# Node layers as pipelines over tiles, and the first norm and chunk maps placed after the first scatter's ranks

### Which function is being tuned?

```python
# Chebyshev layer, twice; prop(h) = norm * segment_sum((h * norm)[src], dst)
X1 = -re_norm * prop(X0) + X0 * (re_norm - 1.0)
X2 = -2.0 * re_norm * prop(X1) + X1 * 2.0 * (re_norm - 1.0) - X0
h = relu(concat([X0, X1, X2], 1) @ W.T + b)
# attention: both projections of h, by node
fs, fd = x @ Wsrc.T + bsrc, x @ Wdst.T + bdst
...
# spline network, first layer: the input is 1, so a node's sums of basis weights (125) meet the weights
h = elu(spline_conv(ones, row, col, basis, idx, stn1_w, stn1_b))   # divided by max(out-degree, 1)
```

### What was edited?

The first norm's operations and the chunk maps leave the first two phases. They are put into the phase of the first scatter, on DVE behind the last ranks, with their stores on SP. x is loaded last. `first_layer` replaces the linear layer, the scaling and the ELU of the spline network's first layer: 20 groups of five tiles pass PE, DVE and ACT. `chebyshev_layer` replaces update, linear layer, scaling and store; the update runs in five pieces of 20 tiles, the layer in 25 groups of four, and the store in five pieces. The second time it also takes in the attention's projection. The staging copy of each group is gone: PE turns `cat` directly. The diff, cut:

```diff
@@ -145,23 +145,19 @@
-def load_edges(nc, g, e, src, dst, attr, x_in, x, h, sq, h_out):
+def load_edges(nc, g, e, src, dst, attr, x_in, x):
-        mean, var = ph.sb("mean", [LO, NT]), ph.sb("var", [LO, NT])
-        att_loaded, x_loaded, normed, h_stored = (ph.sem(s) for s in ("att_loaded", "x_loaded", "normed", "h_stored"))
+        att_loaded, x_loaded = ph.sem("att_loaded"), ph.sem("x_loaded")
-                of = x_in.rearrange("(p c) f -> p c f", p=LO)
-                for lo, hi in NODE_PARTS:
-                    sp.dma_start(x[lo:hi, :, :], of[lo:hi, :, :]).then_inc(x_loaded, 16)
...
-                sp.wait_ge(normed, 1)
-                to = h_out.rearrange("(p c) f -> p c f", p=LO)
+                of = x_in.rearrange("(p c) f -> p c f", p=LO)
-                    sp.dma_start(to[lo:hi, :, :], h[lo:hi, :, :]).then_inc(h_stored, 16)
-                sp.wait_ge(h_stored, 32)
+                    sp.dma_start(x[lo:hi, :, :], of[lo:hi, :, :]).then_inc(x_loaded, 16)
+                sp.wait_ge(x_loaded, 32)
...
-
-            @block.vector
-            def _(dve):
-                dve.wait_ge(x_loaded, 32)
-
-            norm_relu(nc, g, ph, block, x, h, sq, mean[:, :], var[:, :], normed)
@@ -387,16 +376,14 @@
-def tile_starts(nc, g, ph, block, e, starts, maps):
+def tile_starts(nc, g, ph, block, e, starts, cend):
-    total, cend, same = ph.sb("total", [P, NT]), ph.sb("cend", [P, NT]), ph.sb("eq", [P, NT])
-    bm = ph.sb("bm", [P, NC // P])
-    bmi = [ph.sb(f"bmi{k}", [P, NC // P], I32) for k in range(2)]
-    masks, steps_s, mapped, stored = (ph.sem(s) for s in ("masks", "steps", "mapped", "stored"))
+    total = ph.sb("total", [P, NT])
+    masks, steps_s = ph.sem("masks"), ph.sem("steps")
@@ -417,9 +404,7 @@
-            bucket_starts(nc, steps, total[:, :], cend[:, :], starts[:, k, :])
-            chunk_map(nc, g, steps, cend[:, :], same[:, :], NT, bm)
-            nc.vector.tensor_copy(bmi[k][:, :], bm[:, :]).then_inc(mapped, 1)
+            bucket_starts(nc, steps, total[:, :], cend[:, k, :], starts[:, k, :])
@@ -429,13 +414,30 @@
+def tile_maps(nc, g, ph, block, cend, maps, mapped):
+    same, bm = ph.sb("eq", [P, NT]), ph.sb("bm", [P, NC // P])
+    bmi = [ph.sb(f"bmi{k}", [P, NC // P], I32) for k in range(2)]
+    counted, steps_s, stored = ph.sem("counted"), ph.sem("steps"), ph.sem("stored")
+    @block.vector
+    def _(dve):
+        steps = Steps(dve, steps_s)
+        for k in range(2):
+            chunk_map(nc, g, steps, cend[:, k, :], same[:, :], NT, bm)
+            nc.vector.tensor_copy(bmi[k][:, :], bm[:, :]).then_inc(counted, 1)
+            dve.wait_ge(counted, k + 1)
     @block.sync
     def _(sp):
         with nc.allow_non_contiguous_dma("a map of chunks, one word each"):
             for k in range(2):
-                sp.wait_ge(mapped, k + 1)
+                sp.wait_ge(counted, k + 1)
                 sp.dma_start(maps[k].rearrange("(g p) -> p g", p=P), bmi[k][:, :]).then_inc(stored, 16)
         sp.wait_ge(stored, 32)
+        sp.sem_inc(mapped, 1)
@@ -1255,6 +1257,195 @@
+def first_layer(nc, g, name, bt, w, bias, y):
+    T = 5
+    groups = NT // T
+    wide = [LO, T, HID]
+    with Phase(nc, name) as ph:
+        py = [ph.ps(f"py{b}", [LO, T, HID + 1]) for b in range(2)]
+        low = [ph.sb(f"low{b}", wide) for b in range(2)]
+        made, read, lowered, done, steps_s, steps_a = (
+            ph.sem(s) for s in ("made", "read", "lowered", "done", "steps", "steps_a"))
+        with nc.Block() as block:
+            @block.tensor
+            def _(pe):
+                for n in range(groups):
+                    wait(pe, read, n - 1)
+                    for c in range(T):
+                        last = nc.tensor.matmul(py[n % 2][:, c, :], bt[:, n * T + c, :], w, start=True, stop=True)
+                    last.then_inc(made, 1)
+            @block.vector
+            def _(dve):
+                steps = Steps(dve, steps_s)
+                def scaled(n):
+                    ts, p = slice(n * T, (n + 1) * T), py[n % 2]
+                    dve.wait_ge(made, n + 1)
+                    steps(nc.vector.tensor_scalar(g.rdeg[:, ts], p[:, :, HID], 1.0, None, ALU.max))
+                    steps(nc.vector.reciprocal(g.rdeg[:, ts], g.rdeg[:, ts]))
+                    nc.vector.tensor_tensor(y[:, ts, :], p[:, :, 0:HID], bc(g.rdeg[:, ts], 2, wide), ALU.mult
+                                            ).then_inc(read, 1)
+                    dve.wait_ge(read, n + 1)
+                    nc.vector.tensor_tensor(y[:, ts, :], y[:, ts, :], bc(bias, 1, wide), ALU.add
+                                            ).then_inc(lowered, 1)
+                def finished(n):
+                    ts = slice(n * T, (n + 1) * T)
+                    dve.wait_ge(done, n + 1)
+                    dve.wait_ge(lowered, n + 1)
+                    steps(nc.vector.scalar_tensor_tensor(out=y[:, ts, :], in0=y[:, ts, :], scalar=0.0,
+                                                         in1=low[n % 2][:, :, :], op0=ALU.max, op1=ALU.add))
+                for n in range(groups):
+                    scaled(n)
+                    if n:
+                        finished(n - 1)
+                finished(groups - 1)
+            @block.scalar
+            def _(act):
+                steps = Steps(act, steps_a)
+                for n in range(groups):
+                    l = low[n % 2][:, :, :]
+                    act.wait_ge(lowered, n + 1)
+                    wait(act, steps_s, 2 * n + n - 1)
+                    steps(nc.scalar.activation(l, y[:, n * T:(n + 1) * T, :], ACT.Relu, scale=-1.0))
+                    steps(nc.scalar.activation(l, l, ACT.Exp, scale=-1.0))
+                    nc.scalar.activation(l, l, ACT.Copy, bias=-1.0).then_inc(done, 1)
+def chebyshev_layer(nc, g, name, acc, cat, w, bias, out, table, more=None):
+    T = 4
+    groups = NT // T
+    PIECE = 5
+    D3 = 3 * D
+    with Phase(nc, name) as ph:
+        xt = [ph.sb(f"xt{b}", [D3, T, LO]) for b in range(2)]
+        ys = ph.sb("ys", [LO, T, D])
+        pt = [ph.ps(f"pt{b}", [D3, T, LO]) for b in range(2)]
+        py = [ph.ps(f"py{b}", [LO, T, D]) for b in range(2)]
+        updated, turned, kept, made, read, steps_s, filled, stored = (
+            ph.sem(s) for s in ("updated", "turned", "kept", "made", "read", "steps", "filled", "stored"))
+        if more:
+            w2, bias2, second = more
+            xr = [ph.sb(f"xr{b}", [LO, T, D]) for b in range(2)]
+            xt2 = [ph.sb(f"xt2{b}", [D, T, LO]) for b in range(2)]
+            pt2 = [ph.ps(f"pt2{b}", [D, T, LO]) for b in range(2)]
+            py2 = [ph.ps(f"py2{b}", [LO, T, 2 * D]) for b in range(2)]
+            turned2, kept2, made2, related = (ph.sem(s) for s in ("turned2", "kept2", "made2", "related"))
+        tail = 3 if more else 1
+        with nc.Block() as block:
+            @block.tensor
+            def _(pe):
+                for n in range(groups + tail):
+                    if n < groups:
+                        pe.wait_ge(updated, n // PIECE + 1)
+                        wait(pe, kept, n - 1)
+                        for c in range(T):
+                            last = nc.tensor.transpose(pt[n % 2][:, c, :], cat[:, n * T + c, :], g.ident[0:LO, 0:LO])
+                        last.then_inc(turned, 1)
+                    m = n - 1
+                    if 0 <= m < groups:
+                        pe.wait_ge(kept, m + 1)
+                        wait(pe, read, m - 1)
+                        for c in range(T):
+                            last = nc.tensor.matmul(py[m % 2][:, c, :], xt[m % 2][:, c, :], w, start=True, stop=True)
+                        last.then_inc(made, 1)
+                    m = n - 2
+                    if more and 0 <= m < groups:
+                        pe.wait_ge(related, m + 1)
+                        wait(pe, kept2, m - 1)
+                        for c in range(T):
+                            last = nc.tensor.transpose(pt2[m % 2][:, c, :], xr[m % 2][:, c, :], g.ident[0:LO, 0:LO])
+                        last.then_inc(turned2, 1)
+                    m = n - 3
+                    if more and 0 <= m < groups:
+                        pe.wait_ge(kept2, m + 1)
+                        wait(pe, filled, m - 1)
+                        for c in range(T):
+                            last = nc.tensor.matmul(py2[m % 2][:, c, :], xt2[m % 2][:, c, :], w2,
+                                                    start=True, stop=True)
+                        last.then_inc(made2, 1)
+            @block.scalar
+            def _(act):
+                for n in range(groups + tail):
+                    if n < groups:
+                        act.wait_ge(turned, n + 1)
+                        wait(act, made, n - 1)
+                        nc.scalar.copy(xt[n % 2][:, :, :], pt[n % 2][:, :, :]).then_inc(kept, 1)
+                    m = n - 2
+                    if more and 0 <= m < groups:
```

(107 more changed lines are left out.)

### Where does the old version spend its time?

The page is one execution under the profiler, slowest core; times in us unless marked ns, Lnnn a source line. Parts: engine busy times, 40 slices in busy tenths (PEclk is TensorE's granted clock), DMA queues, the critical chain, the costliest instruction groups (busy, mean ns, idle before and its releaser), DMA issues. The chain is left out here.

```text
span 22215.0 us, 270540 instructions
## 1 busy us (share of the span) xinstructions
PE 12099.6 (54%) x63839; PEld 11116.8 (50%) x63840; DVE 13404.3 (60%) x36506; ACT 2057.2 (9%) x4623; POOL 16024.1 (72%) x16546
## 2 busy tenths in 40 slices
PE   2222666667775555666644433334666599763333
PEld 2222666667774444666644433334555499332333
DVE  8887777777776777555433322222666655437888
ACT  0000111111110111000000000000122122220000
POOL 5777677757776777777667767775677677777776
PEclk7656666655557888555555555555555555555555
DMA  5000300011112111111200020001111211677888
GB/s 193 3 3 3 122 15 15 13 34 41 41 41 49 51 54 52 36 39 40 34 15 14 14 15 13 13 13 10 30 30 29 26 31 28 201 238 241 262 261 228
DMA packets 906059, 1437.51 MB, mean 65 GB/s; under 512 B 415170, under 2 KB 604057, under 8 KB 879758
## 3 DMA queue, kind: packets, MB, share of 16 engines
q0 software_dynamic: 608256, 803.77, 15.9%
q1 hardware_dynamic: 297511, 630.68, 9.3%
HBM read 854.70 MB, written 586.40 MB: 65 GB/s over the span
## 5 line engine op out<-in xcount | busy, mean ns | idle before, releaser
L1846 POOL DMA_INDIRECT cell_s<-hold x1664 | 1659.7, 997 | 664.3 <-issue 570.5
L2225 POOL DMA_INDIRECT cells<-toc_pay,toc_at x1664 | 1638.8, 985 | 661.6 <-issue 517.6
L899 POOL DMA_INDIRECT cheb11p_rows<-table,hold x1664 | 1579.6, 949 | 643.4 <-issue 453.3
L2414 POOL DMA_INDIRECT msgs<-msg_out,msg_at x1632 | 1609.6, 986 | 592.7 <-issue 516.6
L827 POOL DMA_INDIRECT rec_d<-wide,recs x1664 | 1636.6, 984 | 552.3 <-issue 525.3
L899 POOL DMA_INDIRECT cheb12p_rows<-table,hold x1664 | 1575.9, 947 | 561.3 <-issue 453.9
L1883 POOL DMA_INDIRECT sum_rows<-corners,cells x1664 | 1576.6, 947 | 540.0 <-issue 493.3
L1373 POOL DMA_INDIRECT att_rows<-table_fst,att_at x1664 | 1592.3, 957 | 513.4 <-issue 509.6
L899 POOL DMA_INDIRECT cheb02p_rows<-table,hold x1664 | 1576.3, 947 | 515.8 <-issue 506.0
L599 POOL DMA_INDIRECT rec_s<-scats_rec,scats_at x1568 | 1559.4, 995 | 522.0 <-issue 496.1
L1966 PE MATMUL sum_sums<-acc 128*125 128x32 f32 x3328 | 737.1, 396 | 1497.5 <-issue 944.6
(11 more groups left out here) (450 smaller groups left out, 33109.2 us busy)
## 6 DMA issues: line engine op xcount, KB each, us to landing
corners<-wide SPq DMA_DIRECT2D x200, 1050.0 KB
cells<-fill_fill SPq DMA_DIRECT2D x96, 578.0 KB
msg_pay<-cells SPq DMA_DIRECT2D x204, 272.0 KB, 2.7
msgs<-fill_fill SPq DMA_DIRECT2D x208, 256.0 KB
cheb02p_msg_rows<-msgs SPq DMA_DIRECT2D x208, 256.0 KB
rec_d<-fill_fill SPq DMA_DIRECT2D x104, 304.0 KB
toc_raw<-rec_d SPq DMA_DIRECT2D x104, 304.0 KB
fse<-att_rows SPq DMA_DIRECT2D x208, 144.0 KB, 1.8
```

The source lines that it names most:

```text
L899: pool.indirect_dma_start(rows[b][:, c, :], None, table[:, :], bass.IndirectOffsetOnAxis(ap=at, axis=0)).then_inc(got[b], 16)
L1846: pool.indirect_dma_start(table[:, :], bass.IndirectOffsetOnAxis(ap=rows(j), axis=0), cells(j), None, bounds_check=P * NC - 1, oob_is_err= ...
L2225: pool.indirect_dma_start(cells[:, :], bass.IndirectOffsetOnAxis(ap=at[b][:, c:c + 1], axis=0), pay[b][:, c, :], None, bounds_check=P * NC ...
L2414: pool.indirect_dma_start(msgs[:, :], bass.IndirectOffsetOnAxis(ap=at[b][:, c:c + 1], axis=0), out[b][:, c, :], None, bounds_check=P * NC - 1,
```

### How fast was the old version?

| | |
|---|---|
| median of the runs | 22,198.24 us |
| profiled execution | 22,216.75 us, span 22,215.0 us |
| GpSimd (POOL) busy | 16,024.1 us (72%) |
| VectorE (DVE) busy | 13,404.3 us (60%) |
| TensorE (PE) busy | 12,099.6 us (54%) |
| ScalarE (ACT) busy | 2,057.2 us (9%) |
| first norm, DVE | 15.4 to 36.4 us |
| first barrier after the counts | 139.8 us; the last map's store was issued at 124.5 us |
| first layer's matmuls (`stn_py`) | 4457.5 to 4500.9 us |
| ELU after it, DVE | 6.8 + 6.8 + 3.5 + 3.5 + 6.8 us, and 5.6 us of waiting for ACT |
| second Chebyshev layer (`cheb1l`), then the projection (`gatf`), then the joint table | 15444, 15507, 15579.6 us |

### What was expected?

Handoff chains set the time of the start and node layers, which no scatter covers, with PE the bound within layers. Savings of 29 (start) + 33 + 21 + 24 (layers) = 107 us give 22,092 us, 8 in 10 between 22,058 and 22,128.

### Faster or slower?

Run time went down by 0.53%.

The changed kernel takes 22,082.83 us (median of five runs, 22,069.43 to 22,085.92) against 22,198.24 us before (22,192.78 to 22,200.29): 115.4 us less, a ratio of 0.9947 with a 95% interval of 0.9933 to 0.9960. The profiled execution after took 22,082.83 us with a span of 22,081.0 us. The profiled execution of before was 18.5 us longer than its own median, so the difference of the two spans, 134.0 us, is too large; the table shows where that lies.

A forecast was written before the change was run, and what follows sets the result against it.

The forecast's parts named there:

- TensorE sets the pace of the layers, so pipelining shortens only what stands around it: Node layers: PE bounds first layer, second Chebyshev layer and projection (72 us); pipelining doesn't shorten them, it hides other work.
- The layers give 33, 21 and 24 us: Node layers pipelined: first about 84 to 51 us, middle about 89 to 68, last 164 to 58 + 72 + about 10.
- Of the 21 us of the norm only 12 come back, because the first phase still waits for 5.4 MB of loads: Start, before the edges are split: ids arrive at 20 us, but waiting for loads leaves about 12 of 21 us gained.
- The maps and the wait for their stores give 24 us at the start: Start: two chunk maps (about 5.2 us each) and DVE's 15.4 us wait for their stores leave, 24 us.
- The work behind the ranks fits under POOL's tail but for 7 us, for two more phases and stores: End of first scatter: 37 us free for about 42 us of maps, norm and stores; two more phases, 7 us charged.
- The start as a whole: Start: norm and maps moved away, less the charge behind the last ranks, gives minus 29 us.
- It ends slower, at 22,240 us, if handoffs aren't hidden by two buffers or the moved work outlasts POOL by 40 us: Slower case: last layer 190 us, first 100, middle gains nothing, moved work outlasts POOL; about 22,240 us, chance of slower 0.02.

### Why was the prediction right, and where a term was off?

It forecast 22,092 us, 106 us less than before; measured were 22,082.83, 115.4 less. The main cause of the gain is that work on DVE, stores and barriers which stood alone before and behind TensorE's stretches in the three node layers now runs under them, and that the first norm and the maps of chunks no longer stand in front of the first scatter. With the layers changed alone, the three layers took 35.7, 19.2 and 24.5 us less, 79.4 together; with the start changed alone, the second scatter began 33.4 us earlier. The sum, 112.8 us, agrees with 111.7 us read in the same way with the whole change (79.3 from the layers, 32.4 from the start), and with the 115.4 us of the medians, whose interval goes from 89 to 149 us.

- *TensorE sets the pace of the layers, so pipelining shortens only what stands around it.* Right. PE's stretches took 43.9, 60.3 and 132.6 us before and 42.3, 60.1 and 130.5 after. With every product made twice they grew by 168.2 us, 0.21 us for each added pass, so PE had no slack.
- *The layers give 33, 21 and 24 us.* Right to within 2.7 us each: 35.7, 19.2 and 24.4. The last layer took 140.5 us, where 58 + 72 of PE and 10 for filling, draining and the store were added up: PE's stretch of 130.5, 4.3 us ahead of it with only one piece of the update (3.2 us), and 5.7 us behind it, the store of the table included. The first layer took 48.8 us instead of 51. The middle one took 67.9 us, and 68 were forecast; it was its time before, put at 89 us, that was too long, as the parts named for it (12.5 + 61 + 12) add to 85.5 and the trace has 87.1.
- *Of the 21 us of the norm only 12 come back, because the first phase still waits for 5.4 MB of loads.* This step failed. The phase of counts begins 18.7 us earlier (POOL's first fill at 34.68 us instead of 53.4). The ids came at 17.4 us, a bit before the estimated 20, DVE and POOL masked the edges until 30.05, and 4.6 us later the next phase began, as it had before (4.4). The loads were not what ended last.
- *The maps and the wait for their stores give 24 us at the start.* Right: from the counts' first fill to the scatter 62.8 us instead of 86.4, which is 23.6 less.
- *The work behind the ranks fits under POOL's tail but for 7 us, for two more phases and stores.* The size was close, 9.9 us, but not its cause. 8.6 us of it are POOL's own: its tail grew from 42.5 to 51.0 us, because three indirect transfers met the norm's long operations on two tensors in SBUF and its relu, and were held until these had ended, for 3.2 to 5.4 us instead of 0.98. With reductions of the same length in their place the tail was 42.2 us, with the maps, stores and phases kept. Only the other 1.4 us can be due to phases and stores. The start as a whole gave 32.4 us where 29 were forecast. That it came so close is partly luck: 6.7 us too little for the norm's place at the start and 2.9 us too little for what comes back behind the ranks partly cancel.
- *It ends slower, at 22,240 us, if handoffs aren't hidden by two buffers or the moved work outlasts POOL by 40 us.* Neither happened: PE stayed busy throughout, and DVE's last long operation ended at 2175.9 us, 13.7 us before POOL's last transfer.

The Trainium skill, page "SBUF — State Buffer", section "Who interferes with whom", says that a DVE instruction with two SBUF inputs contends with a GpSimd instruction that reads SBUF, and that on trn2 a reduction never does. The trace agrees: transfers that meet a subtraction of 3.49 us take 3.22 us, and those that meet a reduction of 3.49 us take 0.98. A remark of the same section of the Trainium skill infers that such two-input operations don't hold up the making of descriptors for GpSimd's transfers. Here the indirect transfers are held up, by up to 2.9 us for one multiplication, and the measurement decides; whether it is the reading of their offsets from SBUF or the making of descriptors that waits, no run separates.

What stays open is the difference between what the traces and the medians of the two halves add up to (112.8 and 139.7 us): the stages that none of the kernels changes differ by up to 16.1 us from trace to trace (4435.7 to 4451.8 us for one and the same code), and why they do wasn't tried.

### What carries over to other kernels?

Look in a chain of short stages for the engine whose busy time fills its stretch: that stretch stays, and what a pipeline gives is the work, stores and barriers around it, which can be read off the profile beforehand to a few microseconds. Work that is moved into the shadow of GpSimd's indirect transfers isn't free because DVE is idle there: price it by kind. Here operations on two tensors in SBUF held a transfer for 3.2 us and more; reductions, and operations with one of two inputs in PSUM, left it at 0.98. When a gain is read between two marks, see what unchanged work lies between them: 7 of the 86 us between the marks of the layers were not the layers'. And before charging a phase with its loads, see which engine reached its last barrier last.

### What did the runs show of the hardware that was not expected?

A long DVE operation with two inputs in SBUF holds up an indirect transfer of GpSimd that begins inside it, until 0.9 us behind its end: 3.2 us for a transfer that starts 1.1 us into an operation of 3.49 us. One that met a multiplication of 3.49 us and the relu of 1.83 us behind it took 5.4 us and ended 0.1 us behind the relu; no run has the relu by itself. A transfer that began 0.17 us before the subtraction kept its 0.99 us. Reductions of the same length, and ScalarE's copy of the same data (2.84 us), stop none. Nor do operations of 3.49 us with one of two inputs in PSUM: the ranks have them all through the first scatter, and the about 500 transfers that begin in one take 0.97 to 0.99 us. And one added pass of an fp32 matmul with its weight load costs the same 0.21 us at a granted clock of 0.50 whether it moves 32, 64 or 65 columns, in all three layers.
